# A four-layer vision tower: fifth projection pass of the scan on half arrays, two weight loads behind a gather, shared-expert units and softmax steps moved

## The diff under test

In the scan, the fifth pass (low weights times high x of the second plane) used 128 rows of which the lower 64 met zeros, once for each token half. It now uses rows 0 to 63 for the first token half and rows 64 to 127 for the second, one matmul behind the other, after both halves' first four passes; `x_top` holds the high part in all 128 rows. In L0, the loads of blocks 2 and 3 wait until the gather of block 1 has landed. In L2, two units of the shared expert move from before the mask's counting to after the plan. In the sparse softmax, for batches 0 and 1, ScalarE subtracts the maximum (as bias of 16 exponentials) and multiplies by the inverse sum (16 copies with a scale); VectorE did both in one instruction each.

```diff
-    "L2": dict(... between=(6, 0, 2, 2), by_tile=(0, 2)),
+    "L2": dict(... between=(4, 0, 2, 4), by_tile=(0, 2)),
...
+    early = BATCHES - 2 if sparse else 0
...
         def turn(g):
-            pe.wait_ge(probs, g + 1)
+            if g < early:
+                pe.wait_ge(act_probs, g + 1)
+            else:
+                pe.wait_ge(probs, g + 1 - early)
...
         def exponentials(g):
             act.wait_ge(lowered, g + 1)
-            part = sc[:, CH * g:CH * g + CH, :]
-            act.activation(part, part, ACT.Exp).then_inc(exps, 1)
+            if g < early:
+                for i in range(CH * g, CH * g + CH):
+                    ins = act.activation(sc[:, i, :], sc[:, i, :], ACT.Exp, bias=mx[:, i:i + 1])
+            else:
+                part = sc[:, CH * g:CH * g + CH, :]
+                ins = act.activation(part, part, ACT.Exp)
+            ins.then_inc(exps, 1)
+
+        def scale(g):
+            if g < early:
+                act.wait_ge(inverted, g + 1)
+                for i in range(CH * g, CH * g + CH):
+                    ins = act.activation(sc[:, i, :], sc[:, i, :], ACT.Copy, scale=total[:, i:i + 1])
+                ins.then_inc(act_probs, 1)
 
         def take_turned(g):
+            scale(g)
...
-            dve.tensor_tensor(part, part, spread(top, 2, SEQ), ALU.subtract).then_inc(lowered, 1)
+            if g < early:
+                dve.sem_inc(lowered, 1)
+            else:
+                dve.tensor_tensor(part, part, spread(top, 2, SEQ), ALU.subtract).then_inc(lowered, 1)
...
+            if g < early:
+                dve.reciprocal(tot, tot).then_inc(inverted, 1)
+                return
             link(dve.reciprocal(tot, tot))
             dve.tensor_tensor(part, part, spread(tot, 2, SEQ), ALU.mult).then_inc(probs, 1)
...
             def project(t, a, made):
-                terms = ((w_high, 0, x_high), (w_high, 0, x_low), (w_low, 0, x_high), (w_high, 1, x_mixed), (w_low, 1, x_top))
+                terms = ((w_high, 0, x_high), (w_high, 0, x_low), (w_low, 0, x_high), (w_high, 1, x_mixed))
                 for s in range(2):
                     for n, (w, k, x) in enumerate(terms):
                         at = 256 * k + 128 * a
-                        mm = pe.matmul(T.bank[2 * a + s][:, 0:HALF], w[t % NW][:, at:at + 128],
-                                       x[:, HALF * s:HALF * s + HALF], start=(n == 0), stop=(n == len(terms) - 1))
+                        pe.matmul(T.bank[2 * a + s][:, 0:HALF], w[t % NW][:, at:at + 128],
+                                  x[:, HALF * s:HALF * s + HALF], start=(n == 0), stop=False)
+                for s in range(2):
+                    at = 256 + 128 * a
+                    mm = pe.matmul(T.bank[2 * a + s][:, 0:HALF], w_low[t % NW][half_of(s), at:at + 128],
+                                   x_top[half_of(s), HALF * s:HALF * s + HALF], start=False, stop=True)
                 mm.then_inc(made, 1)
...
-            dve.tensor_copy(x_top[0:64, :], x_mixed[0:64, :])
+            dve.tensor_copy(x_top[:, :], x_mixed[:, :]).then_inc(x_split, 1)
+            dve.wait_ge(x_split, 4)
...
         for j in range(STEP):
+            if key == "L0" and j == 2:
+                sp.wait_ge(X.gathered[1], 16)
             X.load(sp, j, j)
```

More of the change, by code:

```diff
@@ L50 @@
     "L0": dict(experts=16, top=2, pairs=2, cap=TOKENS, width=384, chunks=3, group=3, between=(2, 0, 2, 2), by_tile=(0,)),
-    "L2": dict(experts=128, top=6, pairs=6, cap=192, width=464, chunks=4, group=5, between=(6, 0, 2, 2), by_tile=(0, 2)),
+    "L2": dict(experts=128, top=6, pairs=6, cap=192, width=464, chunks=4, group=5, between=(4, 0, 2, 4), by_tile=(0, 2)),
     "L3": dict(experts=16, top=3, pairs=3, cap=TOKENS, width=384, chunks=3, group=4),
@@ L567, in head_attention @@
     pt = sb("pt", [128, IMAGES, 2, H3, SEQ]) if space is None else space[1]
+    early = BATCHES - 2 if sparse else 0
+    inverted, act_probs = sem("inverted"), sem("act_probs")
     scored, sc_in, lowered, exps, probs, turned, cleared, pt_in, pv, att_in, step = map(
@@ L720, in lower @@
                 link(ins)
-                link(dve.tensor_copy(top, top8[:, CH * g:CH * g + CH, 0]))
+                if g < early:
+                    link(dve.tensor_scalar(top, top8[:, CH * g:CH * g + CH, 0], -1.0, None, ALU.mult))
+                else:
+                    link(dve.tensor_copy(top, top8[:, CH * g:CH * g + CH, 0]))
                 link(dve.tensor_tensor(kept[:, CH * g:CH * g + CH, :], part,
@@ L1393, in _ @@
         def _(dve):
-            dve.tensor_copy(x_top[64:128, :], T.zero[64:128, 0:TOKENS]).then_inc(x_split, 1)
             dve.reciprocal(inv_a[:, :], p["sA"]).then_inc(inverted, 1)
@@ L1399, in _ @@
             dve.tensor_copy(x_mixed[:, :], xs[:, 1, :]).then_inc(x_split, 1)
-            dve.wait_ge(x_split, 3)
+            dve.wait_ge(x_split, 2)
             dve.tensor_tensor(x_low[:, :], xs[:, 0, :], x_high[:, :], ALU.subtract).then_inc(x_split, 1)
-            dve.tensor_copy(x_top[0:64, :], x_mixed[0:64, :])
+            dve.tensor_copy(x_top[:, :], x_mixed[:, :]).then_inc(x_split, 1)
+            dve.wait_ge(x_split, 4)
             dve.tensor_tensor(x_mixed[64:128, :], xs[64:128, 1, :], x_mixed[64:128, :], ALU.subtract).then_inc(x_split, 1)
```

## What the kernel has to compute

```python
# L2a, selective scan: x is (16, 36, 192), 16 states per channel
delta = softplus(x @ W_delta.T + delta_bias)
B_sel = (x @ W_B.T).reshape(B, Lx, Dx, Nx)
C_sel = (x @ W_C.T).reshape(B, Lx, Dx, Nx)
dA = delta[..., None] * A
A_bar = exp(dA)
Bx = (A_bar - 1.0) / dA * delta[..., None] * B_sel * x[..., None]
h = A_bar[t] * h + Bx[t];  y[t] = sum(h * C_sel[t], axis=-1)      # over t
# L3a: attention, 12 heads of 16; of each row of 36 scores the largest 40% (14) are kept, softmax over them
# L0 / L2: mixture of experts (16 experts, top 2 / 128 experts, top 6) plus a shared expert
out = routed + silu(x @ Wsg) * (x @ Wsu) @ Wsd
```

## Where the time went without the edit

| what | before |
|---|---|
| time, median of 3 (lowest to highest) | 917.07 us (916.01 to 917.59) |
| profiled execution, its own time | 916.22 us |
| span of the profile | 914.4 us |
| mean granted clock of TensorE | 0.92 |
| PE busy | 825.5 us, 90% |
| DVE busy | 397.7 us, 43% |
| ACT busy | 303.4 us, 33% |
| POOL busy | 289.6 us, 32% |

### Its profile

One profiled execution on the slowest core, in us unless ns is written; L12 is line 12 of the kernel. 1 busy time (PEld: TensorE's weight loads), 2 busy tenths in 40 slices (PEclk: granted clock), 3 DMA queues, 4 the chain that ended last, 5 costly groups with the idle time before them and its releaser, 6 DMA issues. The chain is left out here.

```text
span 914.4 us, 18420 instructions
## 1 busy us (share of the span) xinstructions
PE 825.5 (90%) x6257; PEld 672.8 (74%) x6257; DVE 397.7 (43%) x1186; ACT 303.4 (33%) x634; POOL 289.6 (32%) x320
## 2 busy tenths in 40 slices
PE   8995999899989989999889999999999868898991
PEld 5774999565676569996558999999565656698991
DVE  2343222333451478784752222222153965444443
ACT  2430222325462276762301222222334133334340
POOL 0003455200002156760123444444110000257762
PEclk9987999997899989998879999999999877889995
DMA  9715899300000332200336899999841302469885
GB/s 361 275 28 192 290 307 300 115 1 1 1 2 1 127 119 79 73 12 1 135 132 214 291 308 315 313 311 302 249 126 46 114 2 56 154 213 259 276 257 153
DMA packets 56443, 148.84 MB, mean 163 GB/s; under 512 B 7952, under 2 KB 18944, under 8 KB 55872
## 3 DMA queue, kind: packets, MB, share of 16 engines
q1 hardware_dynamic: 47296, 125.10, 40.3%
q0 software_dynamic: 9088, 22.98, 9.5%
HBM read 134.58 MB, written 13.47 MB: 162 GB/s over the span
## 5 line engine op out<-in xcount | busy, mean ns | idle before, releaser
L1478 POOL DMA_INDIRECT L_xr<-x_rows_L,L_rows_in x92 | 93.0, 1011 | 40.3 <-issue 20.0
L2281 DVE TENSOR_TENSOR L_act<-L_hid,bank 116x512 f32<-116x512 f32 (+1 forms) x56 | 35.8, 640 | 153.5 <-ACT L_hid L2250 153.5
L2170 POOL DMA_INDIRECT y_rows_L<-L_yb,L_rows_out x56 | 55.7, 995 | 99.5 <-ACT L_yb L2256 90.4
L2250 ACT ACTIVATE L_hid<-bank 116x512 f32<-116x512 f32 (+1 forms) x56 | 31.3, 559 | 158.7 <-PE bank L2220 158.7
L2214 PE MATMUL bank<-L_xtb,L_w 128*116 128x128 f32 (+1 forms) x464 | 57.5, 277 | 0.0
L2214 PEld LDWEIGHTS bank<-L_xtb,L_w 128*116 128x116 f32 (+1 forms) x464 | 55.0, 187 | 0.0
L2230 PE MATMUL bank<-L_w,L_act 116*128 116x192 f32 (+1 forms) x232 | 45.8, 338 | 0.0
L1544 POOL TENSOR_TENSOR L_s_up<-L_s_hid,L_s_up 116x288 f32<-116x288 f32 (+1 forms) x10 | 8.2, 818 | 114.3 <-ACT L_s_up L1538 114.3
L1378 POOL TENSOR_TENSOR ssm_w_low<-ssm_wbc,ssm_w_high 128x512 fp32r<-128x512 f32 x24 | 31.1, 1300 | 38.1 <-ACT ssm_w_high L1333 38.1
L2214 PE MATMUL bank<-L_xtb,L_more 128*116 128x128 f32 (+1 forms) x352 | 42.6, 273 | 0.0
L2256 ACT ACTIVATE L_yb<-bank,L_xr 128x192 f32<-128x192 f32 x56 | 23.6, 421 | 54.9 <-PE bank L2230 44.6
(11 more groups left out here) (460 smaller groups left out, 1867.6 us busy)
## 6 DMA issues: line engine op xcount, KB each, us to landing
L_w<-in_L2w SPq DMA_DIRECT2D x20, 696.0 KB, 5.7
L_more<-in_L2w SPq DMA_DIRECT2D x20, 696.0 KB, 5.8
L_w<-in_L2w SPq DMA_DIRECT2D x20, 384.0 KB, 6.7
L_more<-in_L2w SPq DMA_DIRECT2D x20, 384.0 KB, 7.4
L_w<-in_L0w SPq DMA_DIRECT2D x12, 576.0 KB, 5.4
L_more<-in_L0w SPq DMA_DIRECT2D x12, 576.0 KB, 4.5
ssm_wbc<-in_wBC SPq DMA_DIRECT2D x24, 256.0 KB, 2.7
L_w<-in_L3w SPq DMA_DIRECT2D x16, 384.0 KB, 3.9
```

The source lines that it names most:

```text
L1478: pool.indirect_dma_start(self.xr[j][:, :], None, self.x_rows[:, :], bass.IndirectOffsetOnAxis(ap=at, axis=0))\
L2170: pool.indirect_dma_start(X.y_rows[:, :], bass.IndirectOffsetOnAxis(ap=rows_out[h][:, j:j + 1], axis=0), y[s + j][:, :], None).then_inc(st ...
L2250: act.activation(hid[j][:, :, :], cols(gate_bank[j % 2][0:N, 0:C * R], C), ACT.Silu).then_inc(acted, 1)
L2281: dve.tensor_tensor(act_out[j][:, :, :], hid[j][:, :, :], cols(up_bank[j % 2][0:N, 0:C * R], C), ALU.mult)\
```

## Forecast, written ahead of the run

The scan was taken as the largest term, with TensorE its limit. The sum was 917.1 + 11.3 (scan) - 3.0 (sparse softmax) - 1.8 (second routed layer) - 3.0 (first routed layer) = 920.6 us, range 903.5 to 926.

## Timing with the edit

The kernel now needs 0.91% more time.

| what | before | after |
|---|---|---|
| time, median (lowest to highest) | 917.06 us (916.01 to 917.59) | 926.98 us (926.35 to 927.17) |
| ratio after / before, 95% interval | | 1.0091 (1.006 to 1.0122) |
| span of the profile | 914.4 us | 925.1 us |
| mean granted clock of TensorE | 0.92 | 0.916 |
| PE busy | 825.5 us | 844.3 us |

The kernel became 9.9 us slower by the medians, and 8.3 us (5.5 to 11.2) by the ratio. The median is 1.0 us above the top of the range that was given, and 6.4 us above the forecast; the ratio's interval, 922.6 to 928.2 us, reaches over the top of the range.

The account below looks back on a forecast made before the run.

Parts of the forecast that it names:

- The scan is bound by TensorE: In the scan's tiles: TensorE is the limit, with passes every 0.13 us; VectorE waits 0.53 us before each tile's product.
- A round trip between row shapes costs 0.40 us: In the scan's projections: each change between 128-row and 64-row weights costs 0.2 us, and a projection has two.
- The two halves run side by side and save one pass: In the scan: two 64-row passes run at once on the array's halves, so a projection loses one pass, 0.13 us.
- The tiles' term, +11.3 us: In the scan: a projection grows 0.27 us, a tile 0.54 us; some 21 of 24 tiles are TensorE-bound, giving +11.3 us.
- The gains elsewhere, -7.8 us: Outside the scan: -3.0 us in the sparse softmax, -1.8 in the second routed layer, -3 in the first.
- Holding back two of the four blocks' loads in L0: First routed layer: with four of eight weight loads held back, half of TensorE's 6.2 us wait goes, -3 us.
- The sparse softmax: In the sparse softmax: two batches lose VectorE's subtraction and multiplication, 0.76 us each, giving -3.0 us.
- The step that ScalarE's idle time holds the work moved to it: In the sparse softmax: ScalarE does both operations in 16 small instructions a batch, and its idle time holds them.
- Moving one pair of shared units: Second routed layer: a pair, 1.84 us, goes behind the mask and fills TensorE's wait for the block table, -1.8 us.
- The rival of the prediction: In the scan: shape change hidden, halves overlap fully, gain 5.5 us, kernel 903.8 us; chance of faster by over 0.2%: 0.36.

## Review

### Why the prediction was right in its main step and 6 us short in the sum

The kernel was forecast at 920.6 us (before 917.1) and took 926.98. The main cause of the loss is what the prediction named. In the scan, each change of TensorE between 128-row and 64-row weights holds up the flow of passes; a round trip costs 0.39 us, and the two halves side by side give back 0.13 us. That makes 0.25 us a projection, 0.50 us a tile, and 11.3 us for the 24 tiles (92.9 us before, 104.15 after). What made the sum too low: the 3 us that holding back two weight loads in the first routed layer was to give did not come, and the stretch of the scan ahead of its tiles (+3.0 us, at a lower granted clock) and the last layer's end (+1.7 us) had no term. The second routed layer gave 1.8 us more than its term.

**The scan is bound by TensorE: right.** With the fifth passes left out altogether, a tile fell from 3.63 to 3.0 to 3.1 us, where VectorE runs without a break. The new passes land where nothing can hide them.

**A round trip between row shapes costs 0.40 us: right.** The estimate came from another stage, where the shared expert's four 128-row passes took 1.16 us instead of 0.96 and its four 64-row passes 0.68 instead of 0.48. Three kernels measured it in the scan. With the fifth passes put last but on 128 rows a tile took 3.61 us. With the same two passes on 64 rows, both on the lower half, it took 4.40. With each behind its own token half, four changes of shape instead of two, it took 5.17. The steps give 0.395 and 0.385 us a round trip. The order of the passes is not the cause, nor are the 64-row passes as such, as the last of these kernels has as many of them as the one before it. The Trainium skill has the rule in its page "TensorEngine Tiling (Array Packing)", section "Tiling Modes": "Mode switching requires drain". The traces agree that every change costs, and show where: the first pass of the new shape starts 0.22 us after the pass ahead of it, where 0.13 is usual, and the pass behind it starts 0.10 to 0.11 us late again. In the whole change this is 0.22 us to the pair, 0.33 us from the pair to the next 128-row pass (the late step behind one change and the one ahead of the next), and 0.24 us to the pass after that.

**The two halves run side by side and save one pass: right.** On different rows a tile took 4.13 us, on the same rows 4.40 us: 0.135 us a projection. The same page of the Trainium skill, under "Key Properties", says that different tiles of the array can load weights and multiply in parallel; this pair of kernels shows the multiplications doing so.

**The tiles' term, +11.3 us: right in size, by two small misses that cancel.** The estimate used 0.27 us for a projection and 21 tiles. The trace shows 0.25 us, and a sum of 11.25 us, which is 22 to 23 tiles' worth. With the scan's part alone the 24 tiles took 104.12 us and the kernel 1.0162 (1.0087 to 1.0237) times its time before, in part through stages that it left unchanged.

**The gains elsewhere, -7.8 us: wrong in their terms.** Without the scan's part, the change took 0.991 (0.9882 to 0.9937) of the time before, -8.3 us. That this is near -7.8 is luck, as the stages show; in the whole change the three stages gave about 6 us:

- Holding back two of the four blocks' loads in L0 was to give 3 us, half of TensorE's wait of 6.2 us before the first block. It gave at most 0.4 us: the wait went from 6.16 to 5.77 us, and five other kernels with the loads as before had 4.6 to 6.1. This step failed: half of the wait was counted as a gain without asking what else would end it. The gathers did land sooner after their issue (the median of seven went from 4.8 to 3.0 us). In the kernel before, GpSimd issued the last of the four at 79.1 us, it landed at 83.35 us, and the block began 0.65 us behind; in four other kernels with the loads as before that distance was 0.65 to 0.68 us. In the whole change this gather landed at 82.9 us, but SyncE issued the last held-back load from 83.29 to 83.63 us, where it had been done at 74.8, and the block began 0.59 us behind that. The change without its scan part shows the same 0.59 us. So what holding back gave at the gathers, it took back at SyncE. This is read from the traces; no kernel that removes one of the two waits was run.
- The sparse softmax was to give 3.0 us by taking two subtractions and two multiplications of 0.76 us off VectorE. VectorE's work in it, from the first of its instructions to the last, took 41.46 to 41.49 us in all six kernels with the softmax as before, 38.69 us in the change without its scan part and 39.45 us in the whole change: 2.8 and 2.0 us less. The step that ScalarE's idle time holds the work moved to it held without the scan's part, and failed by 0.70 us with it. ScalarE's 16 small instructions take 3.56 us a batch, and batch 0's transposes start 3.2 us later than before. In the whole change the last exponential then stood behind batch 1's transposes, for which ScalarE waited 4.53 us, and VectorE waited 0.70 us for it. The change without its scan part has the same softmax code and no such wait. Its TensorE did the same 42 matmuls ahead of those transposes in 7.90 us instead of 8.68, at a higher granted clock. The Trainium skill, page "ScalarE: Activation LUTs", section "What ACT_TABLE_LOAD costs", has 280 ns + 0.833 ns an element for an instruction whose bias is a pointer operand, which would be 310 ns for 36 elements (an estimate); the trace has 309 ns for the exponentials.
- Moving one pair of shared units was to give 1.8 us in L2. The stage got 3.6 us shorter. The mask's counting started only 0.4 us earlier in the stage than before, as TensorE's granted clock ahead of it was lower (0.52 against 0.89 from 16 to 20 us into the stage). Three kernels without the move that had a like clock there (0.53 to 0.63) started it 1.7 to 1.8 us later than the whole change, which is the gain forecast. Most of the stage's gain goes with the clock: the last 32 passes of the shared expert's second product took 11.06 us before, partly at the lower level (0.72 over that stretch), and 8.03 us after, all at 1.00:

```profile
469.27 11.06 PE L1522 MATMUL bank<-L_s_up,par_L1f 116*128 116x288 f32 x32 [1.34 <-DVE L_s_up L1544]
...
483.49 8.03 PE L1553 MATMUL bank<-L_s_up,par_L1f 116*128 116x288 f32 x32 [1.35 <-DVE L_s_up L1575]
```

These passes took 9.6 to 11.1 us in the six kernels without the move and 8.03 in both with it; the stage took 58.6 to 60.7 us without it, and 53.7 and 56.7 with it. That the move is what kept the clock up is likely but not shown.

**What the prediction had no term for: the granted clock.** The stretch of the scan before its tiles took 16.57 us before and 19.61 us after, with a granted clock of 0.90 and 0.74. The difference is as large as the largest of the terms that missed. It does not need the new code: of the eight profiles, the kernel before and the one with only the order changed took 16.57 us; the change without its scan part and the kernel without fifth passes, both with the scan's norm and split exactly as before, took 19.61 us; the other four took 19.60 to 19.61. Two values and nothing between. The L3f stage to the end, at 1.7 us more after, spreads from 154.8 to 160.4 us between these kernels too. The Trainium skill, page "TensorE: Matmul & The Clock Gate", section "What's actually happening", says that the number of slow matmuls at a start varies from run to run of the same kernel; here the same code in different kernels shows two outcomes. Why a given kernel gets one of the two was not settled. That the whole change took the longer one in each of its runs (926.35 to 927.17 us) is likely but not shown, as the trace of one run was read.

Together: +11.3 for the tiles, +3.0 for the clock before them, -3.6 in L2, -2.2 in L3a, +1.7 in L3f and +0.5 elsewhere make the 10.7 us of the span. The rival of the prediction, that the change of shape is hidden in single-pass matmuls and the scan gains 5.5 us, falls: it is not hidden at all.

### What to carry to other kernels

Before half-array matmuls are put into a chain of full-array ones, count the changes of row shape. Here a round trip cost 0.39 us, so a pair of 288-column passes side by side, which saves 0.13 us, loses. By an estimate from these two numbers, the trade turns only with three such pairs in a row between two changes, or more; this was not tried. Such a cost can be read beforehand from any stage that already changes shape: take the time of a group and subtract its passes. And name what ends a wait before counting half of it as a gain, and what will end it next: two loads held back made the gathers faster and were then themselves the last thing before the block.

### What the runs showed of the hardware

- A change from 128-row to 64-row weights and back cost 0.385 to 0.395 us in fp32r passes of 288 columns; the estimate from the fp32 passes of another stage was 0.40. It hardly depends on whether one 64-row pass stands between (0.385 us) or two on the same rows (0.395 us beside their own time).
- The cost of one change of shape has two parts in the trace. The first pass of the new shape starts 0.22 us after the pass ahead of it instead of 0.13, and the next one starts 0.24 us after it instead of 0.13, when it has the same shape. The first pass then shows 0.39 to 0.40 us instead of 0.29, whether it has 64 or 128 rows; the second of two 64-row passes on the same rows shows 0.29 again. With fp32 passes in the shared expert, the distances are 0.33 to 0.34 us instead of 0.24.
- In the first routed layer, the first block's matmuls began 0.65 to 0.68 us after the landing of the last gather issued before the block, in five kernels, and 0.59 us after the end of SyncE's last issue in the two where that came later.
- The scan's norm and the split of its input took either 16.57 or 19.61 us, at a granted clock of 0.90 or 0.74, also in kernels whose code for it is the same.
